# A fused embedding, linear-attention and mixture-of-experts layer: image 2 routed in two rounds, token weights loaded as one row, no closing GpSimd drain, new engine orders

**Profile.** How to read it: one execution, slowest core, us unless ns; L and a number is a source line. 1 busy time by engine, 2 the same in 40 slices (tenths; PEclk the granted TensorE clock), 3 DMA queues, 4 the chain that set the end, 5 groups by cost and what they waited for, 6 DMA issues and landing times.

```text
span 600.5 us, 13878 instructions
## 1 busy us (share of the span) xinstructions
PE 566.9 (94%) x4844; PEld 529.9 (88%) x4844; DVE 377.7 (63%) x986; ACT 333.2 (55%) x889; POOL 335.2 (56%) x392
## 2 busy tenths in 40 slices
PE   6999999999989999869999999999999999999993
PEld 5897798789868867668999999999999999999992
DVE  4857865888757878754637649458275484583640
ACT  4688785577657776514636537266274472662520
POOL 5434323222844875661496759675776686757323
PEclk9999998999979999959999999999999999999997
DMA  8992301210211211235362651824607417243003
GB/s 294 255 316 77 123 10 56 76 55 28 96 50 37 85 34 45 85 101 186 104 151 69 209 92 34 242 22 132 159 8 220 78 45 231 22 115 41 4 9 41
DMA packets 44890, 60.61 MB, mean 101 GB/s; under 512 B 4577, under 2 KB 33185, under 8 KB 44833
## 3 DMA queue, kind: packets, MB, share of 16 engines
q1 hardware_dynamic: 37152, 50.02, 26.7%
q0 software_dynamic: 7680, 9.86, 9.7%
HBM read 41.82 MB, written 18.05 MB: 100 GB/s over the span
## 4 chain that ended last, share of the span: by engine, by line
PE 84%; DVE 6%; issue 2%; DMA 2%; ACT 2%; SPq 1%; POOL 1%; DVEq 0%; POOLq 0%; ACTq 0%
PE ps L1950 48%; PE ps L1997 15%; PE ps L2171 3%; PE ps L2185 3%; PE ps L1992 3%; PE ps L2130 2%; PE ps L2166 2%; PE ps L1971 1%; PE ps L2200 1%; DMA sb_gnw<-in_L_attn_g_norm_w 1%; PE ps L2146 1%; PE ps L2178 1%; DVE sb_att L1719 1%; DMA sb_h<-in_txt 1%; PE ps L2096 1%
## 5 line engine op out<-in xcount | busy, mean ns | idle before, releaser
L1950 PE MATMUL ps<-sb_xe_hi,sb_rounded 128*128 128x256 f32 (+1 forms) x1024 | 207.4, 297 | 1.0 <-DVE sb_xe_lo L1910 1.0
L1950 PEld LDWEIGHTS ps<-sb_xe_hi,sb_rounded 128*128 128x128 f32 x1024 | 165.9, 190 | 1.2 <-DVE sb_xe_lo L1910 1.2
L1950 PE MATMUL ps<-sb_xe_lo,sb_rounded 128*128 128x320 f32 (+1 forms) x512 | 151.5, 296 | 0.0
L1950 PEld LDWEIGHTS ps<-sb_xe_lo,sb_rounded 128*128 128x128 f32 x512 | 96.9, 189 | 0.0
L1997 PE MATMUL ps<-sb_rounded,sb_h_hi 128*128 128x256 f32 x512 | 94.3, 285 | 0.0
L1460 DVE TENSOR_TENSOR sb_dec<-ps,sb_gate 128x256 f32<-128x256 f32 (+1 forms) x121 | 55.2, 456 | 56.1 <-ACT sb_gate L1164 53.3
L1164 ACT ACTIVATE sb_gate<-ps 128x256 f32<-128x256 f32 (+1 forms) x121 | 49.1, 406 | 67.5 <-PE ps L1950 66.5
L998 POOL DMA_INDIRECT out_rows<-sb_att,sb_s_token x40 | 61.8, 1545 | 29.4 <-DVE sb_att L1471 23.0
L1997 PEld LDWEIGHTS ps<-sb_rounded,sb_h_hi 128*128 128x128 f32 x512 | 78.2, 188 | 0.0
L1490 DVE TENSOR_TENSOR sb_h_lo<-sb_dec,sb_h_hi 128x256 fp32r<-128x256 f32 x128 | 71.8, 561 | 4.2 <-ACT sb_h_hi L1425 3.8
L1997 PE MATMUL ps<-sb_rounded,sb_h_lo 128*128 128x256 f32 x256 | 71.9, 281 | 0.0
(11 more groups left out here) (224 smaller groups left out, 1132.9 us busy)
## 6 DMA issues: line engine op xcount, KB each, us to landing
sb_raw<-in_L_ffn_W SPq DMA_DIRECT2D x16, 512.0 KB
sb_x_in<-in_L_ffn_W SPq DMA_DIRECT2D x16, 512.0 KB
sb_x_in<-in_x SPq DMA_DIRECT2D x14, 512.0 KB, 5.4
xe_rows<-sb_xr SPq DMA_DIRECT2D x3, 1457.5 KB, 10.4
sb_att<-xe_rows SPq DMA_DIRECT2D x32, 132.5 KB, 2.2
sb_xn<-in_L_ffn_W SPq DMA_DIRECT2D x8, 512.0 KB, 3.9
sb_h<-in_L_ffn_W SPq DMA_DIRECT2D x8, 512.0 KB, 4.7
out_rows<-sb_h SPq DMA_DIRECT2D x16, 128.0 KB, 1.7
```

Of the source, the lines that this page charges most:

```text
L1950: ins = pe.matmul(out_ap, lhs, rhs, start=(first and i == 0), stop=(last and i == n - 1))
```

**Old kernel.**

| | us |
|---|---|
| median of 3 runs | 603.79 (600.67 to 606.45) |
| the profiled execution, measured from outside | 602.32 |
| its span | 600.5 |
| TensorE busy | 566.9 (94%) |
| VectorE / ScalarE / GpSimd busy | 377.7 / 333.2 / 335.2 |
| mean granted TensorE clock | 0.969 |

**Reference program.**

```python
h = einsum('bhid,oi,od->bho', x, weighted_sum, weight)       # x: 4 x 512 x 256 x 4
h = concatenate([h, txt], axis=1)                            # 4 x 544 x 256
n = layernorm(h)
q, k, v = n @ Wq, n @ Wk, n @ Wv;  gk = log_sigmoid(n @ Wg1 @ Wg2 + bg2) / 16
S_t = exp(gk_t) * S_(t-1) + k_t v_t^T;  o_t = S_t q_t / 4    # 16 heads of 16
h = h + (rms_norm(o) * g_norm_w * silu(n @ Wg)) @ Wo
xf = layernorm(h);  logits = xf @ Wr                         # 8 experts, top 2, capacity 680
xe = rows of xf sent to each expert, in order of arrival, up to capacity
out = h + sum over the two experts of weight * (silu(xe @ W1) * (xe @ W3)) @ W2
```

**Modification.** Token weights: one DMA brings the 1024 weights to partition 0 as one row, one DMA brings all weighted sums. After 8 (not 16) warming transposes TensorE multiplies a row of ones with the four quarters of that row, which puts a copy on all 128 partitions into PSUM banks 2 and 3, and the products read them there. The first two embeddings take their pairs in the order in which the products stand in VectorE's list (2, 0, 3, 1). Image 2's groups are routed as two rounds, 10 to 12 and 13 to 14; rounds 4 and 5 are the LATE ones. The block is opened with `no_gpsimd_drain=True`. All five lists are new.

```diff
-WARM = 16
+WARM = 8
-ROUNDS = [(0, 5), (5, 10), (10, 15), (15, 18), (18, 20)]
+ROUNDS = [(0, 5), (5, 10), (10, 13), (13, 15), (15, 18), (18, 20)]
...
+NTH_PROD = [s[1] for s in STEPS["dve"] if s[0] == "we_prod"]
...
-        tokw = att_flat[:, KT * D:KT * D + DP * D].rearrange("p (d o) -> p d o", d=DP)
+        tok_row = att_flat[0:1, KT * D:(KT + DP) * D]
...
         def token_products(eng, need, n):
 
-            for half in range(2 if n else 1):
-                need.once(ready[f"tok_in{half}"], 32)
+            need.once(ready["tok_in"], 16)
+            need.once(ready["spread"], 2 * n % DP + 2)
             first = 2 * n % DP
             return eng.tensor_tensor(prod[:, 2 * n:2 * n + 2, :], xn[:, 2 * n // DP:2 * n // DP + 1, :].to_broadcast([P, 2, D]),
-                                     tokw[:, first:first + 2, :], ALU.mult)
+                                     ps[2 + first // 2].rearrange("p (d o) -> p d o", d=2), ALU.mult)
...
-        block = ctx.enter_context(nc.Block())
+        block = ctx.enter_context(nc.Block(no_gpsimd_drain=True))
...
                 if kind == "tok_load":
-                    n = at[0]
-                    two = slice(2 * n, 2 * n + 2)
-                    sp.dma_start(xn[:, n, :], tok_sum[n, :, :]).then_inc(ready[f"tok_in{n}"], 16)
-                    sp.dma_start(tokw[:, two, :], tok_weight.rearrange("p (d o) -> p d o", d=DP)[:, two, :]).then_inc(
-                        ready[f"tok_in{n}"], 16)
+                    sp.dma_start(tok_row[:, :], tok_weight).then_inc(ready["row_in"], 16)
+                    sp.dma_start(xn[:, 0:DT, :], tok_sum.rearrange("h p o -> p h o")).then_inc(ready["tok_in"], 16)
...
             for _ in range(WARM):
                 pe.transpose(ps[0][:, 0:P], ident[:, :], ident[:, :])
+            pe.wait_ge(consts, 1)
+            pe.wait_ge(ready["row_in"], 16)
+            for d in range(DP):
+                pe.matmul(ps[2 + d // 2][:, d % 2 * D:(d % 2 + 1) * D], ones[0:1, :], tok_row[0:1, d * D:(d + 1) * D],
+                          start=True, stop=True).then_inc(ready["spread"], 1)
...
                         need.once(first_landed[c], 16)
-                        for k in range(KT):
+                        by_need = [2 * NTH_PROD[n] + i for n in range(KT // 2) for i in range(2)]
+                        for k in by_need:
                             if k % 2 == 0:
                                 need(low_engine("we_prod", k // 2), "we_prod", k // 2)
                             ins = pe.matmul(bank, x_first[c][:, k * P:(k + 1) * P], prod[:, k, :],
-                                            start=(k == 0), stop=(k == KT - 1))
+                                            start=(k == by_need[0]), stop=(k == by_need[-1]))
...
     if name == "L0_tok_weight":
-        return np.broadcast_to(a.T.reshape(1, DP * D), (P, DP * D))
+        return a.T.reshape(1, DP * D)
```

More of the change, by code:

```diff
@@ L161 @@
[L161 to L163 removed]
+constants we_prod.2 we_prod.0 we_prod.3 we_prod.1 we_split.0 we_split.2 x_split.0.3.1 ln1_stats.0.4 we_split.1
+we_split.3 ln1_stats.0.1 ln1_stats.0.0 w5_split.2 w5_split.1 ln1_newton.0.0 w5_split.3 wg_split ln1_stats.0.2
@@ new lines @@
+ln1_stats.2.2 x_split.3.0.0 router.0.2 x_split.2.3.0 scores.1.1 mix.1.0 ln1_newton.2.0 state.1.0 ln1_stats.2.3
+scores.1.2 xn_turn.2.4 x_split.3.1.1 ln1_newton.2.1 mix.1.1 x_split.3.1.0 state.1.1 attn_out.1.0 router.0.4
+ln2_stats.1.0 state.1.2 router.0.1 mix.1.2 xn_turn.2.1 xn_turn.2.3 attn_out.1.1 ln2_stats.1.1 xn_turn.2.2 router.0.3
+shift.0 ln2_newton.1.0 xn_turn.2.0 scores.1.3 og.1.2 top2.0 ln1_stats.3.0 attn_out.1.2 ln2_stats.1.2 mix.1.3
+low_proj.2.0 limits.0 weigh.0 low_proj.2.1 scores.1.4 slots.0 state.1.3 attn_out.1.3 ln2_stats.1.3 router.1.1
@@ new lines @@
+ln2_stats.3.1 router.2.3 og.3.2 state.3.2 weigh.2 attn_out.3.2 ln2_stats.3.2 state.3.3 router.2.4 ln2_newton.3.0
+slots.2 mix.3.4 mix.3.3 top2.3 limits.3 shift.3 router.3.1 router.3.0 weigh.3 attn_out.3.3 ln2_stats.3.3 router.3.2
+shift.4 slots.3 attn_out.3.4 top2.4 ln2_stats.3.4 limits.4 ln2_newton.3.1 weigh.4 slots.4 router.3.3 router.3.4
+shift.5 top2.5 weigh.5 limits.5 early_turn.1 early_turn.0 early_turn.2 slots.5 early_up.1 early_split.1 early_up.0
+counts early_split.0 early_up.3 early_split.3 early_up.2 early_split.2 early_up.5 early_split.5 early_up.4
```

240 lines of the change are left out of this document (115 added, 125 removed).

**Forecast.** It took TensorE to bound the experts' stretch and a chain of waits the time before; −2.8 (token weights) + 1.0 (two rounds) − 4.5 (drain) = −6.3 from 602.32 gave 596.0, stated as 597.5 beside the runs, range 591.5 to 604.0.

**After the run.** New time over old: 0.986, so faster.

The changed kernel took 594.91 us (median of 4 runs, 592.98 to 596.00) where the kernel before took 603.09 beside it: ratio 0.986 (95% interval 0.982 to 0.989), 8.6 us or 1.4% faster. Forecast were 597.5 and a range of 591.5 to 604.0. The profiled executions: 602.32 with a span of 600.5 before, 594.90 with a span of 593.1 after, 7.4 us less.

A forecast was written before the change was run, and what follows sets the result against it.

The forecast's parts named there:

- The drain: Tail behind the last scatter: closing without GpSimd's drain saves 4.5 of 5.9 us, bounds 0 and 5.4.
- The rival by which the tail stays: Kernel's end: something other than the drain fills the 5.9 us, so only −1.8, 602.0; chance 0.17.
- Token weights: Start: smaller token-weight loads end the products earlier, so embed.0.3 starts at 19.6 instead of 22.36, −2.8 us.
- it carries through: From embed.0.3 on: the 2.8 us reach the end, since a chain follows and later loads wait for steps.
- The spread: Start: TensorE spreads the weight row with four 128x256 float32 matmuls at 0.45 us each, at most 1.8 us.
- Image 2 in two rounds and the new orders: Routing before the experts: two rounds lose 1.0 us for the whole part; the rest of the new orders count 0.
- slots.2 stands behind ln2_newton.3.0: VectorE's order in routing: that chain ends at 245.7, slots.2 at 246.9, 1.6 us later than before.
- The give-back: Routing: if slots.2 keeps its place, counts and rank.5 no longer ahead of the turns give 2 us back.
- The better middle: Stall at 170 behind image 3's text load goes, saving 2.4 us and about 2 of low clock: 593.0; chance 0.17.
- The slower rival: Image 2's second half-round: late slots.3 delays the expert's fetch, deciding from 262; at 265, 606.5; chance 0.10.
- The clock at the start: About 5 to 6 us: fewer warming transposes let TensorE's clock fall, embeddings cost 2 to 3 more: 599.5; chance 0.06.
- Nothing in this change can shorten: Experts' stretch, about 285 us to the last matmul: TensorE is always busy at full clock, so no gain.

The follow-up runs named there:

- the row alone: Kernel before with one token-weight row, its spread by TensorE and 8 warming transposes; old orders, old rounds, drain kept: 603.97 us, ratio 1.000.
- the kernel without the drain: Kernel before with one edit, the block closing without GpSimd's drain: 597.87 us, ratio 0.992 (0.989 to 0.996).
- the split alone: Kernel before with image 2 routed in two rounds in its old orders, copied rows and drain kept: 608.09 us, ratio 1.007.
- its second profile: Profile from the changed kernel, unedited, run again six times beside the kernel before: 596.37 us, ratio 0.990 (0.987 to 0.994).

**Why the prediction was right, and where its steps were not.**

The total was right and the drain carried it. Two other terms were wrong, in opposite directions.

- **The drain, −4.5** (0 to −5.4). 3.9 in the profiles, 4.7 (2.7 to 6.6) by the times of the edit alone. The rival by which the tail stays falls: 2.0 us are left behind the last landing. The Trainium skill, "Runtime: NRT & Kernel Launch", section "The launch sequence", lists a closing barrier, a reset of semaphores and a rearming of the rings, by its figures about 5 us together, an estimate. The trace doesn't have them in the span's tail; whether they lie behind the span no run here shows.
- **Token weights, −2.8.** Two steps failed. The first is that embed.0.3 starts earlier because the products end earlier. It started at 18.87, 3.5 us earlier, more than said, but with the copied rows in the same orders at 18.60: the new orders made that lead. By the prediction's own sign of failure, "if the end of the four products does not reach embed.0.3", this term failed. With the row alone it came 2.5 us earlier, by an earlier landing of `gnw`, which the sum had not. The second is "it carries through". Alone, 2.3 us of lead reached 168 us and not the end: ratio 1.000 (0.996 to 1.004). In the new orders 0.5 to 1.2 of the 3.8 us were left at 57. What eats the lead of the row alone is settled only in part: that execution has the low clock earlier and longer at 170 (0.55 in 172 to 182 us, 0.66 before) and a text load that took 5.5 us to land, where the same load took 4.5 in the kernel without the drain.
- **The spread, 1.8 us "as a bound from above".** 3.78. The rows from which I took 0.45 per product lie at 14.5 us; at 4 to 7 us the same product takes 0.85. Hence the products ended at 8.76 and not at 7.6. It did no harm, because embed.0.3 doesn't wait for them.
- **Image 2 in two rounds and the new orders, +1.0 and 0.** The step that failed is "slots.2 stands behind ln2_newton.3.0 … I get 245.7": it came at 238.2. I had taken two steps out of a chain of before, and all steps of images 2 and 3 ahead of it had moved too. So the sum was 1.0 us of loss where the change gained, ahead of the drain, 3.5 us in the profiles and between 1 and 5 by the times. The runs show that it takes both, in the places tried: 4.1 us slower for the split without these orders, 5 to 8 for these orders without the split. The give-back was foreseen and came, but larger: rank.5 and the low halves took the place of the slack. That the total of the sum came out within 1.1 us of the profiled execution (596.0 against 594.90) is luck in these two terms: −1.8 was said for them together, and −3.5 was there, from other causes.
- **The better middle** (a rival at 593.0). It was half there: in the good executions the stall at 170 leaves no low clock. Its mechanism, the text load, was the right one, and so was the new VectorE order, in part: with 4.8 us to landing in both, TensorE idles 1.4 us in the old orders (the split alone) and 0.7 in the new. Its cure is the swap of two loads, which the change doesn't have.
- **The slower rival** (slots.3 late). slots.3 came about 1 us after GpSimd had done its six scatters, and GpSimd waited 1.81 us. It needed far more to decide, and slots.2 was early by more.
- **The clock at the start.** TensorE doesn't idle there any more, and no end was lost: a rival that I had priced at 0.06. What I had set against it, that the clock stayed at 1.00 from 5 to 10 us in the earlier trace rows, was misread: TensorE was at half rate there all the time (last section).
- **"Nothing in this change can shorten" the experts' stretch.** It became 1.3 us shorter (last section); the sum had 0.

Of the signs: products below 8 us: no (8.76). embed.0.3 at 19 to 20: 18.9. slots.2 near 244: 239.2. Fetch at 259 to 260: 256.3. First product of early_up at 266.5: 266.2, which is right with two wrong steps ahead of it. Last matmul near 588.3: 586.6. Last scatter to the end: 2.0 behind the landing, as forecast.

**What to carry to other kernels.**

Price each part of a change by a run of its own before a sum is believed: here two parts that cost time alone gained together, and one that led by 2.3 us for 140 us was worth nothing at the end. Ask of a gain at an early step what the next step waited for: embed.0.3 came 3.5 us earlier with the new token weights, and as early without them. A short stall of TensorE costs more than its length where the clock may fall behind it, in some executions only; taking it away (a 32 KB load put ahead of 1 MB that isn't urgent) narrows the spread of times and lowers the median. When one stream's wait is taken from a handover, look at the other stream that ends there: the early and the late rows were balanced to 2 us.

**What the runs showed of the hardware that was not expected.**

**TensorE's rate at the start.** The granted clock is shown as 1.00 from the first instruction, but the records are twice as long at first. Columns as above, the changed kernel, the kernel before, and the changed kernel in its second profile (TensorE alone):

```profile
7.00:8.00 1.00, 1.00 (x4) 0.55 (x3) 0.66 (x2) 0.79 (x2) 1.00 (x2) 1.00 0.97 365
...
12.00:13.00 1.00, 1.00 (x6) 0.88 (x5) 0.93 (x2) 1.00 (x4) 0.00 (x0) 1.00 1.11 348
```

```profile
12.00:13.00 1.00, 1.00 (x4) 0.81 (x3) 1.00 (x3) 0.54 (x2) 0.00 (x0) 1.00 1.08 373
```

```profile
12.00:13.00 1.00, 1.00 (x3) 1.00 1.13 335
```

Records of 128x256 start 0.43 us apart until 10.5 us in the first, until about 13.2 in the second and until 13.0 in the third, and 0.22 apart afterwards. That these are the two levels, 1.2 and then 2.4 GHz, is seen in the kernel without the drain: its records stand 0.22 apart at 7.4 to 7.9, and 0.43 apart from 9.5 to 15.2, where the clock is shown as 0.50:

```profile
10.00:11.00 1.00, 1.00 (x4) 0.50 0.99 382
```

TensorE had idled from 5.4 to 7.1 and from 8.3 to 9.5 there. Since the first and the third are one program, the moment of the rise is chance of the execution, at least in part. The early rise was worth nothing either: ln1_newton.0.0 came at 20.7 with the rise at 10.5 and at 20.5 with the rise at 13.0. The Trainium skill, "TensorE: Matmul & The Clock Gate", Part 1, says that the low level is the default and activity lifts it. I had set that aside because the first windows read 1.00; the spacing of the records bears the page out, and the clock's column doesn't show it there.

**Small products and the clock.** With rank.5's twelve products of 16 columns and less between the first two blocks of early_up, the clock rose at about 272 in one execution and at 270.4, ahead of them, in another; with them behind both blocks it rose at 266 to 268. Counted from the first product of the expert it is 12, 3.6 and 5.0 us. One execution each doesn't show that the small products hold the clock down.

**The experts' pace goes with the number of rounds.** The block of 192 products comes every 39.65 us in the ten profiles with two rounds for image 2, whatever the orders, and every 39.82 to 39.89 in the four with one round (the first of each pair of lines is with the round joined in the new orders, the second with the split in the old ones):

```profile
321.07 25.44 PE ps L1950 x192
360.92 25.44 PE ps L1950 x192
```

```profile
318.21 25.29 PE ps L1948 x192
357.86 25.29 PE ps L1948 x192
```

From the first expert to the end that is 1.3 us of the 8.6, in a stretch in which I had said that nothing could change. No instruction there is touched by the diff. What does differ is the tile cum, which has one row of 32 bytes more for the sixth round, so that every tile behind it, the experts' operands among them, lies 32 bytes further. The instructions ahead of the experts are more by one round too. Which of these is the cause, if either, was not tried.
